# Attention and a modulated product in one kernel: another order of the work between the softmax of a pair and the residuals of the pair before

## The diff under test

Four engines get another order within a step; no operation is added or removed. VectorE transposes batch 0's blocks right after the first residual of batch 0, ahead of the reciprocal of batch 1's softmax sum. POOL scales y of batch 0 ahead of all of batch 1's normalizing and y of batch 1 after one of its four chunks instead of two, and adds the bias last. ScalarE makes yx_hi of batch 0 ahead of k_hi. SyncE issues the load of the x of pair p+2 after both batches' block writes instead of ahead of them (its wait for the bias add moves with it).

```diff
@@ SyncE, step
+                place_p(p, 0)
+                take_p(p, 0)
+                place_p(p, 1)
                 if p.k + 2 < PAIRS:
                     sp.wait_ge(xb_done, p.count(1, 1))
                     load_x(p.at(2))
-                for b in range(2):
-                    place_p(p, b)
-                    take_p(p, b)
+                take_p(p, 1)
@@ POOL, step
                 normalize(p, 0, range(NC))
+                if back:
+                    scale_y(p.at(-1), 0)
+                normalize(p, 1, range(0, 1))
+                if back:
+                    scale_y(p.at(-1), 1)
+                normalize(p, 1, range(1, NC))
                 add_bias(p)
-                if back:
-                    scale_y(p.at(-1), 0)
-                normalize(p, 1, range(0, 2))
-                if back:
-                    scale_y(p.at(-1), 1)
-                normalize(p, 1, range(2, NC))
@@ ScalarE, step
                 exps(p, 1, range(H))
+                if back:
+                    keep_yx_hi(p.at(-1), 0)
                 if ahead:
                     keep_k_hi(p.at(1))
                 if back:
-                    keep_yx_hi(p.at(-1), 0)
                     keep_yx_hi(p.at(-1), 1)
@@ VectorE, step
                 invert_sum(p, 0)
                 if back:
                     first_residual(p.at(-1), 0)
+                transpose_blocks(p, 0)
                 invert_sum(p, 1)
-                transpose_blocks(p, 0)
                 if back:
                     first_residual(p.at(-1), 1)
```

More of the change, by code:

```diff
@@ L345, in step @@
                 normalize(p, 0, range(NC))
-                add_bias(p)
                 if back:
                     scale_y(p.at(-1), 0)
-                normalize(p, 1, range(0, 2))
+                normalize(p, 1, range(0, 1))
                 if back:
                     scale_y(p.at(-1), 1)
-                normalize(p, 1, range(2, NC))
+                normalize(p, 1, range(1, NC))
+                add_bias(p)
             run_pairs(step)
```

## The program it belongs to

```python
# x: (128 batches, 128 tokens, 512); 16 heads of 32; one image key and value per batch
def L0(x, cond):                       # attention with an image token
    q, k_word, v_word = split(x @ c_attn_w + c_attn_b, 3)
    k = concat([cond @ uk_w.T + uk_b, k_word]); v = concat([cond @ uv_w.T + uv_b, v_word])
    attn = softmax(where(causal, q k^T / sqrt(32), -10000) + mask)
    return (attn @ v) @ c_proj_w + c_proj_b

def L1(E, y, weight):                  # y = cond
    w = weight * y / sqrt(512)
    w = w * rsqrt(sum(w * w) + 1e-8)
    return w @ E.reshape(512, 128)     # per batch

x = x + L0(x, cond)                    # first residual
x = x + L1(x, cond, weight)            # second residual
```

## The kernel as it stood

| | |
|---|---|
| time, median of 3 runs | 2548.8 us (2548.78 to 2554.53) |
| profiled execution | 2549.75 us, span 2548.0 us |
| busy PE / PEld / DVE / ACT / POOL | 91% / 80% / 74% / 61% / 42% of the span |
| chain of waits, share by engine | ACT 41%, PE 36%, DVE 19%, issue 2%, DMA 1%, POOL 1% |
| TensorE idle before the modulated product (A<-yx_hi,l_hi), released by DVE yx_lo | 111.8 us in all |
| TensorE idle before the query projection (B<-xT_hi,w_hi), released by DVE xb | 42.9 us in all |
| DMA queue q1 | 386.21 MB, 49.1% of the 16 engines' span |
| load of x (512 KB), issue to landing | 3.6 us median |
| write of blocks (4 x 256 KB) and their read (1024 KB) | 4.8 us and 5.9 us median |

### One profiled run, no edit

How to read it: one execution, slowest core, us unless ns; L and a number is a source line. 1 busy time by engine, 2 the same in 40 slices (tenths; PEclk the granted TensorE clock), 3 DMA queues, 4 the chain that set the end, 5 groups by cost and what they waited for, 6 DMA issues and landing times.

```text
span 2548.0 us, 61813 instructions
## 1 busy us (share of the span) xinstructions
PE 2330.5 (91%) x23200; PEld 2049.3 (80%) x23200; DVE 1874.2 (74%) x6545; ACT 1555.6 (61%) x5668; POOL 1079.3 (42%) x969
## 2 busy tenths in 40 slices
PE   6799999999999999999999999999999999999995
PEld 6688888878888888888888888888888888888885
DVE  3677777787777777787777777777777777777774
ACT  4656756756756656656656656656656656657653
POOL 0334434444444444444444444344344344344342
PEclk8899999999999999999999999999999999999997
DMA  4355455454454454454454454454554554554553
GB/s 166 100 172 156 135 176 152 138 178 150 139 179 146 144 178 144 146 179 138 151 178 137 153 170 141 157 165 143 160 168 139 161 169 136 162 158 147 162 154 97
DMA packets 159516, 390.16 MB, mean 153 GB/s; under 512 B 16752, under 2 KB 33136, under 8 KB 142832
## 3 DMA queue, kind: packets, MB, share of 16 engines
q1 hardware_dynamic: 159216, 386.21, 49.1%
HBM read 218.11 MB, written 168.03 MB: 152 GB/s over the span
## 4 chain that ended last, share of the span: by engine, by line
ACT 41%; PE 36%; DVE 19%; issue 2%; DMA 1%; POOL 1%; SPq 0%; POOLq 0%; DVEq 0%; ACTq 0%
ACT S L389 31%; PE B L721 12%; PE att L751 8%; DVE pB L549 6%; PE A L677 5%; DVE yx_lo L490 5%; ACT aT_hi L476 5%; PE A L678 5%; PE A L679 5%; DVE k_lo L501 4%; ACT S L449 3%; ACT xT_hi L363 2%; DVE k_lo L504 2%; DVE xb L556 1%; POOL S L322 0%
## 5 line engine op out<-in xcount | busy, mean ns | idle before, releaser
L389 ACT ACTIVATE S<-S,nmax 128x129 f32<-128x129 f32 x2048 | 795.8, 413 | 1.0 <-DVE nmax L538 1.0
L322 POOL TENSOR_TENSOR S<-S,rz 128x512 f32<-128x512 f32 x512 | 520.3, 1043 | 537.5 <-DVE rz L542 537.5
L449 ACT ACTIVATE S<-att 128x1032 f32<-128x1032 f32 x256 | 266.1, 1039 | 748.5 <-PE att L751 748.5
L531 DVE CUSTOM_DVE_ANT_0 S<-S,maskb 128x129 f32<-128x129 f32 x2048 | 620.9, 368 | 138.0 <-POOL S L342 137.4
L342 POOL TENSOR_SCALAR_AFFINE_SELECT S<-S 128x1024 f32<-128x1024 f32 x256 | 284.1, 1110 | 892.7 <-ACT S L449 892.7
L389 ACT ACTIVATION_READ_ACCUMULATOR S<-S,nmax 128x1 f32 x2048 | 432.5, 211 | 0.0
L677 PE MATMUL A<-yx_hi,l_hi 128*128 128x256 f32 x1024 | 295.7, 289 | 111.8 <-DVE yx_lo L490 111.7
L677 PE MATMUL B<-xT_hi,w_hi 128*128 128x256 f32 x1024 | 295.6, 289 | 42.9 <-DVE xb L556 42.6
L677 PE MATMUL A<-xT_hi,w_hi 128*128 128x256 f32 x1024 | 295.9, 289 | 22.6 <-DVE w_lo L490 11.5
L677 PEld LDWEIGHTS A<-yx_hi,l_hi 128*128 128x128 f32 x1024 | 195.1, 191 | 123.6 <-issue 111.9
L549 DVE STREAM_TRANSPOSE pB<-S 128x2048 f32<-128x2048 f32 x128 | 291.4, 2277 | 1.1 <-POOL S L322 0.9
(11 more groups left out here) (102 smaller groups left out, 5706.7 us busy)
## 6 DMA issues: line engine op xcount, KB each, us to landing
p_blocks<-pB SPq DMA_DIRECT2D x512, 256.0 KB, 4.8
pT<-p_blocks SPq DMA_DIRECT2D x128, 1024.0 KB, 5.9
xin<-in_x SPq DMA_DIRECT2D x64, 512.0 KB, 3.6
vrow<-v_rows SPq DMA_DIRECT2D x64, 512.0 KB, 3.6
out<-xb SPq DMA_DIRECT2D x64, 512.0 KB, 6.8
maskb<-in_mask_Bx1x1xS_ff SPq DMA_DIRECT2D x64, 128.0 KB, 6.8
S<-in_L_cond_c_attn_w SPq DMA_DIRECT2D x2, 768.0 KB, 8.5
pB<-in_L_cond_uk_w SPq DMA_DIRECT2D x1, 1024.0 KB, 7.5
```

Of the source, the lines that this page charges most:

```text
L322: nc.gpsimd.tensor_tensor(s, s, rz[:, b, heads].unsqueeze(2).to_broadcast([P, HC, P]), ALU.mult).then_inc(norm_done, 1)
L389: last = nc.scalar.activation(S[b][:, h, :], S[b][:, h, :], ACT.Exp, bias=nmax[:, b, h:h + 1], accum_out=zsum[:, b, h:h + 1])
L449: nc.scalar.activation(S[n // 2][:, heads, :].rearrange("p (c j) k -> p j c k", c=2), scores[:, :, :, 0:KEYS], ACT.Copy, scale=QSCALE).the ...
L531: last = nc.vector.tensor_tensor_reduce(out=S[b][:, h, :], in0=S[b][:, h, :], in1=maskb[:, p.slot, b, :], scale=1.0, scalar=LOWEST, op0=AL ...
```

## Forecast, written ahead of the run

The prediction took one loop over all engines, through scores, exponentials and VectorE's small operations, to bound each of 62 middle pairs. 62 x 0.85 = 53 us, less a few for hand-overs, gave 49: 2500 us, range 2488 to 2522.

## On the chip

New time over old: 0.9574, so faster.

The changed kernel takes 2441.94 us (median of 4 runs, 2439.27 to 2443.77) where the kernel before takes 2549.32 us: a ratio of 0.9574, 95% interval 0.9557 to 0.959, 107.4 us less. The direction was forecast, the size was not: 107 us against 49, outside the range of 2488 to 2522.

The account below looks back on a forecast made before the run.

Parts of the forecast that it names:

- what bounds the kernel: In each middle pair, one loop: scores, ScalarE's exponentials, then VectorE's small operations that TensorE's modulated product waits for.
- the first half: Behind the exponentials, k_lo released by ScalarE's k_hi, starting at 1238.35 instead of 1239.20: 0.85 us a pair.
- TensorE's wait for the residual: On TensorE, 42.9 us in all: claimed to go but add nothing, since TensorE then waits for yx_lo.
- behind it k_lo and yx_lo keep their lengths: On VectorE, after k_lo's earlier start: k_lo and yx_lo take as long as before, leaving the gain at 0.85 us a pair.
- the late load of x: Lands by 1253.4, perhaps 1256, ahead of use near 1259.14; if 1.5 us late, 2589 us; slower overall given 0.07.

## Review

### Why the prediction had the direction right and half the size

The prediction said: VectorE's transpose of batch 0 moves under ScalarE's exponentials; k_lo (VectorE's low part of the next pair's keys) then waits for ScalarE's k_hi alone and starts 0.85 us earlier in each of 62 pairs; k_lo and yx_lo (the low part of the scaled residual), which TensorE's modulated product waits for, keep their lengths; 53 us, less a few. Measured were 107 us, a ratio of 0.9574 (0.9557 to 0.959).

**The main cause of the outcome.** The modulated product starts 1.77 us earlier behind the exponentials in the mean of the middle pairs (1.82 in the pair read): 0.86 us because k_lo starts earlier, and 0.91 us (0.96) because VectorE's operations from k_lo on collide less with POOL's. 62 x 1.77 = 110 us; 107 were measured. Some of the gain was given back: in five pairs the stretch from ScalarE's first copy of scores to the end of its exponentials was 0.1 to 2.4 us longer than the 23.55 us of the kernel before, 4.5 us in all, and in each of the five TensorE waited 1.35 to 2.24 us for read-back blocks.

**Right: what bounds the kernel, and the first half.** Behind the exponentials the loop goes through VectorE. Counted from the end of the exponentials, k_lo moved from 3.08 to 2.22 us, 0.86 for the 0.85 forecast, and what it waits for is ScalarE's k_hi, as said. That the two agree to 0.01 us is partly luck: the prediction put k_lo at 3.16 us before and 2.31 after, both some 0.09 too high. TensorE's wait for the residual went from 42.9 to 0.6 us, and its wait for yx_lo (46.8 us) stayed the larger, as said too. VectorE's move is needed for it: with all other parts of the change in place and only this one undone, k_lo stood at 3.08 us again and the gain shrank to 27.5 us (2519.6 us). With this move alone the gain was 69.6 us (2477.6 us), and k_lo started even earlier, at 1.71 us, since k_hi was not yet put behind a yx_hi copy.

**The step that failed: "behind it k_lo and yx_lo keep their lengths".** The time from k_lo's start to the product was read as fixed. It is not: it was 4.91 us before, 3.95 after, 5.14 with VectorE's move alone and 4.42 with all but that move. What varies is the subtraction for the image token's key, 8 values in a partition (1.09, 0.18, 0.46 and 0.68 us), and the two yx_lo (2.20, 2.13, 3.04 and 2.13 us; in the 3.04 lies a gap of 0.15 us for ScalarE's yx_hi). Both read two operands from SBUF, and POOL's normalizing chunks, which read and write SBUF, run beside them. In the kernel before, in the changed one and in the three variants with a part undone or alone, the subtraction ends 0.03 us (median) behind the end of the chunk beside it, in 60 or more of the 64 pairs: its length is what is left of that chunk. The proof is the kernel before with POOL's last two chunks of batch 1 cut to one column of each head and nothing else touched: the small subtraction fell to 0.18 us, the two yx_lo to 1.35, and the kernel to 2451.1 us, 96 us less. The kernel before was thus losing 0.91 us a pair in the subtraction and 0.85 in the two yx_lo to POOL; the change recovered the first and left most of the second (2.13 us against 1.35).

**Luck.** The prediction did not see this second half of the gain. It came because, in the new order, the subtraction meets a chunk 0.14 us before its end. With the same orders of VectorE, ScalarE and POOL, and only the load of x put back ahead of the block writes, it took 0.55 us.

A warning stood in the trace of before: 1.09 us for 8 values in a partition, when the same engine's operation on 16 values, the negated maximum, took 0.18. The chain of waits listed that operation with the others and the prediction took its length as it stood. A duration that is far too long for its size can be a wait, as here, although no idle time is shown for it.

The Trainium skill ("SBUF — State Buffer", section "SBUF: two separate sides") says that VectorE and GpSimd share one pair of SBUF ports as an exclusive lock for a whole instruction, which a VectorE operation with two SBUF inputs takes against a GpSimd operation that reads SBUF, and that the other then fully blocks. The traces agree: before the change the small subtraction started at 1240.67, while POOL's scaling of y still ran (to 1240.73); a chunk followed that one from 1240.70 to 1241.74, and the subtraction ended at 1241.76. They agree in the other direction too: in the changed kernel a chunk that started 0.01 us after a yx_lo took 1.57 us instead of 1.04, and POOL's chunks grew from 1043 to 1161 ns in the mean. The four large operations of k_lo, with one operand in PSUM, kept 1.63 to 1.66 us in all these kernels.

**Right: the late load of x.** The prediction feared that x might land too late and expected that it would stay hidden. It did: its time to landing rose from 3.6 to 5.4 us and ScalarE's copy of the transposed x waited 1.0 us in the whole run. What the prediction did not see is that the move was forced: with the load back in front of the block writes, and the bias add last, the writes started 9.1 us after the blocks were ready and the kernel took 3011.8 us (one execution).

**Open.** Which engine goes first when both are ready at the end of an operation is not settled: before, a POOL chunk went ahead of the first yx_lo (1.04 us for the chunk, 1.60 for yx_lo), and after, the first yx_lo (0.68 us) went ahead of a chunk (1.57 us). Nor was the part of ScalarE's new order tried by itself, or POOL's; ScalarE's puts k_lo 0.5 us later than VectorE's move alone does (2.22 against 1.71 us), in a kernel that is 36 us faster.

### What to carry to other kernels

Before an operation's length is carried over into a new order, compare it with its size: if a tiny operation is long, look at what the engine beside it does at its start and end, and price the collision, not the operation. Where VectorE operations with two SBUF operands stand on the critical path, as here, POOL work beside them is part of their cost; cutting that work out of the stretch for one run shows its price. And when one engine's operation is put last, look for the queue that waits for it in order: here a load and, behind it, every block write.

### What the runs showed of the hardware that was not expected

Time lost to the other engine is booked as busy time of the one that stands still, and not as idle time: with the same instructions, VectorE's busy time fell by 47 us and POOL's rose by 64 us. A subtraction of 8 values in a partition took between 0.16 and 1.12 us, by where it fell in a POOL operation of 1.0 us: it ended 0.03 us behind that operation's end.
